# One batch-pipelined attention-and-experts kernel: mask products on VectorE, merged stack DMAs, a reordered opening

### What is the reference?

```
x  = L0_attn_x                                   # (4, 512, 128)
xn = layernorm(x)
x  = x + attn(xn) + ffn(xn)
# attn: 16 heads of 8; softmax attention inside chunks of 16 tokens, once over the
#       plain sequence and once over the sequence taken with stride 3; then Wo
# ffn:  x = x + mla(rmsnorm(x));  x = x + moe(rmsnorm(x))
# mla:  low-rank k, q, v with rope; causal softmax attention over all 512 tokens, 16 heads of 8
# moe:  one shared expert and 7 routed ones, the top 2 of a sigmoid router
```

### Which lines change?

- The four mask products per batch that GpSimd made are made by VectorE; ScalarE keeps its four.
- In batch 0 the rounding of the q side into parts moves from ScalarE and GpSimd to VectorE, and each part is stored as soon as it is rounded. The stores give each part to its terms by a broadcast on both sides; the terms are numbered in another order.
- The DRAM copy of the parts has rows for the whole stack (64 for each half, its constant rows written once at the start), so one DMA of 114 partitions fills a stack instead of two of 48. There are two DRAM buffers instead of four, a wait that goes with them, and a semaphore for each buffer.
- The opening: VectorE's and GpSimd's memsets stand ahead of the statistics; the fused weights (WF) are made before the first transpose; xr is computed straight from x, and xn after the fused weights. The first local steps stand a little earlier.
- The layout of w_mla, and with it of the partitions of k and q, has the half of the heads innermost; the tables of c_rope follow.
- The six warm-up matmuls that stood ahead of the step list stand at the step WF, now the second one.

The diff, cut to its core:

```diff
 SCALE = float(HD) ** -0.5
 NEG = -1e30
 TERMS = 6
-STORES = (((0, 3, 0), (3, 2, 0), (5, 1, 0)),
-          ((0, 3, 0), (3, 2, 1), (5, 1, 2)))
+STORES = ((slice(0, 3), slice(3, 5), slice(5, 6)), (slice(1, 6, 2), slice(0, 5, 4), slice(2, 3)))
 SLOT = 64
 SHIFT_ROW = TERMS * HD
 STACK_ROWS = SHIFT_ROW + 2
+FILL = SLOT - SHIFT_ROW
 P_RING = 2
 PT_RING = 1
 KD_PARTS = 4
 OUTPUT_AT = 3
+
+WARM = {("WF",): 6}
 
 
 def columns(widths):
 
 SPREAD = {
     "scores": [(-0.425, 4.13)],
-    "local": [(-0.349, 0.217), (0.682, 1.537), (1.566, 2.55), (2.462, 3.111)],
+    "local": [(-0.415, 0.151), (0.682, 1.537), (1.566, 2.55), (2.462, 3.111)],
     "project": [(-0.241, 0.196), (0.2, 1.358), (1.405, 2.134)],
     "stacks": [(-0.922, -0.922), (0.514, 0.514), (1.48, 1.48), (2.141, 2.141)],
     "values": [(-2.253, -2.253), (0.262, 0.262), (1.367, 1.367), (3.099, 3.099)],
...
 
     first = project(0)
     lead = [step for step in first if step == ("XT", 0, 1) or step[0] in ("MA", "MB")]
-    steps = first[:1] + lead[:1] + [("WF",)] + lead[1:] + [("ST", 0)]
+    steps = first[:1] + [("WF",)] + lead + [("ST", 0)]
     steps += [step for step in first[1:] if step not in lead] + [("KD", 0, n) for n in range(KD_PARTS)]
     at = SPREAD
 
...
         rt_sum = sb("rt_sum", [P, 2, NT])
         expert_w = sb("expert_w", [P, TILES, 8])
 
-        parts_dram = nc.dram_tensor("parts_dram", [B, 2, 2, TERMS, HD * H // 2, S], BF16, kind="Internal").ap()
+        parts_dram = nc.dram_tensor("parts_dram", [2, 2, 2, SLOT, H // 2 * S], BF16, kind="Internal").ap()
         v_dram = nc.dram_tensor("v_dram", [B, P, X, QUADS, VX], F32, kind="Internal").ap()
         rows_dram = io["c_rows"].bitcast(BF16)
...
+                for side in range(2):
+                    sp.dma_start(parts_dram[n, side, 0, SHIFT_ROW:, :],
+                                 rows_dram[FILL * side:FILL * side + FILL, :]).then_inc(rows_out, 16)
             for b in range(2):
-                for hp in range(2):
-                    row = SLOT * hp + SHIFT_ROW
-                    sp.dma_start(k_stack[b][row:row + 2, :, :],
-                                 rows_dram[0:2, :].rearrange("o (a n) -> o a n", n=S)).then_inc(k_ones_in[b], 16)
+                row = SLOT + SHIFT_ROW
+                sp.dma_start(k_stack[b][row:row + 2, :, :],
+                             rows_dram[0:2, :].rearrange("o (a n) -> o a n", n=S)).then_inc(k_ones_in[b], 16)
             for step in steps:
                 kind, b = step[0], step[1] if len(step) > 1 else 0
                 if kind == "LV" and step[2] == (QUADS - 1) // 4:
...
                                      v_dram[b, :, g, i0:i1, :].rearrange("(q k) i c -> k q (i c)", k=CHUNK)).then_inc(v_diag_in, 16)
                 if kind == "MB":
                     side = step[2]
-                    sp.wait_ge(split_ready, 2 * b + side + 1)
-                    for hp in range(2):
-                        for t0, nt, part in STORES[side]:
-                            rows = slice(SLOT * hp, SLOT * hp + SLOT)
-                            src = parts[rows, side, part:part + nt, :]
-                            if side:
-                                src = parts[rows, side, part:part + 1, :].broadcast_to((SLOT, nt, S))
-                            sp.dma_start(parts_dram[b, side, hp, t0:t0 + nt].rearrange("t p n -> p t n"),
-                                         src).then_inc(parts_out[side], 16)
+                    if b >= 2:
+                        sp.wait_ge(stacks_in[b % 2], STACK_IN * (b // 2))
+                    for part in range(3):
+                        if b or part == 2:
+                            sp.wait_ge(split_ready, 2 * b + side + 1)
+                        else:
+                            sp.wait_ge(rounded[side], part + 1)
+                        terms = STORES[side][part]
+                        nt = len(range(*terms.indices(TERMS)))
+                        for hp in range(2):
+                            to = parts_dram[b % 2, side, hp, 0:SHIFT_ROW, :].rearrange("(t d) (a n) -> (d a) t n", d=HD, n=S)
+                            sp.dma_start(to[:, terms, :], parts[hp::2, side, part:part + 1, :]
+                                         .broadcast_to((SLOT, nt, S))).then_inc(parts_out[side], 16)
                 if kind == "ST":
                     if b >= 2:
                         wait_full(sp, ("E", b - 2, GROUP_ORDER[-1], NT - 1, 0))
+                    else:
+                        sp.wait_ge(rows_out, 16 * 4)
                     for side in range(2):
                         sp.wait_ge(parts_out[side], 16 * 6 * (b + 1))
-                        for hp in range(2):
-                            src = parts_dram[b, side, hp].rearrange("t (d a) n -> (t d) (a n)", d=HD)
-                            rows = slice(SLOT * hp, SLOT * hp + SHIFT_ROW)
-                            dst = q_stack[b % 2][rows, :, :] if side else k_stack[b % 2][rows, :, :]
-                            sp.dma_start(dst.rearrange("p a n -> p (a n)"), src).then_inc(stacks_in, 16)
+                        dst = (q_stack if side else k_stack)[b % 2]
+                        src = parts_dram[b % 2, side].rearrange("h r n -> (h r) n")
+                        sp.dma_start(dst[0:SLOT + SHIFT_ROW].rearrange("p a n -> p (a n)"),
+                                     src[0:SLOT + SHIFT_ROW, :]).then_inc(stacks_in[b % 2], 16)
                 if kind == "SHIFT":
                     _, b, g = step
                     wait_drained(sp, step)
...
                 pool.wait_ge(sqrt_out, n)
 
             link(nc.gpsimd.memset(half[:], 0.5))
-            root(1, range(1))
             link(nc.gpsimd.memset(k_part[:], 0.0))
             link(nc.gpsimd.memset(q_part[:], 0.0))
             nc.gpsimd.memset(v_rows[:], 1.0).then_inc(v_rows_set, 1)
             pool.wait_ge(v_rows_set, 1)
+            root(1, range(1))
             nc.gpsimd.memset(pT_loc[:], 0.0).then_inc(pT_cleared, 1)
             pool.wait_ge(pT_cleared, 1)
 
...
                     _, b, n = step
                     if n == 0:
                         wait_drained(pool, ("LQ", b))
-                        pool.wait_ge(heads_in, 16)
                         if b:
                             wait_full(pool, ("LS", b - 1, NLU - 1))
-                    nc.gpsimd.tensor_scalar(k_diag[:, :, n, :], k_part[:], head_mask[:, n:n + 1], None,
-                                            ALU.mult).then_inc(k_diag_by_pool, 1)
-                    pool.wait_ge(k_diag_by_pool, KD_PARTS * b + n + 1)
                     top, par = divmod(n, 2)
                     rows = slice(SLOT * top, SLOT * top + SLOT)
                     to, col = q_part[rows, par ^ top], CHUNK * par
...
                     wait_drained(pool, ("LW", b))
                     link(nc.gpsimd.tensor_tensor(x[:, tb, :], x[:, tb, :], x1[:], ALU.add))
                     pool.sem_inc(summed, 1)
-                if step[0] == "MB" and step[1] == 0:
-                    side = step[2]
-                    pool.wait_ge(rounded, 2 * side + 1)
-                    nc.gpsimd.tensor_tensor(rest[:], rot[:, side, :], parts[:, side, 0, :],
-                                            ALU.subtract).then_inc(rest_ready, 1)
-                    pool.wait_ge(rounded, 2 * side + 2)
-                    pool.wait_ge(rest_ready, side + 1)
-                    nc.gpsimd.tensor_tensor(parts[:, side, 2, :], rest[:], parts[:, side, 1, :],
+                if step == ("MB", 0, 0):
+                    pool.wait_ge(rounded[0], 1)
+                    nc.gpsimd.tensor_tensor(rest[:], rot[:, 0, :], parts[:, 0, 0, :], ALU.subtract).then_inc(rest_ready, 1)
+                    pool.wait_ge(rounded[0], 2)
+                    pool.wait_ge(rest_ready, 1)
+                    nc.gpsimd.tensor_tensor(parts[:, 0, 2, :], rest[:], parts[:, 0, 1, :],
                                             ALU.subtract).then_inc(split_ready, 1)
-                    pool.wait_ge(split_ready, side + 1)
+                    pool.wait_ge(split_ready, 1)
                 if step[0] == "MB" and step[1] > 0:
                     _, b, side = step
                     n = 2 * b + side + 1
...
                     if b < 2:
                         act.wait_ge(ones_set, 2)
                     drain(step, v_mla[:, b % 2, :, :, 0:HD], bank[:].rearrange("p (i h d) -> p i h d", i=NT, h=H))
-                elif kind == "MB" and b == 0:
-                    side = step[2]
-                    act.wait_ge(rot_ready, side + 1)
-                    nc.scalar.copy(parts[:, side, 0, :], rot[:, side, :]).then_inc(rounded, 1)
-                    act.wait_ge(rest_ready, side + 1)
-                    nc.scalar.copy(parts[:, side, 1, :], rest[:]).then_inc(rounded, 1)
+                elif step == ("MB", 0, 0):
+                    act.wait_ge(rot_ready, 1)
+                    nc.scalar.copy(parts[:, 0, 0, :], rot[:, 0, :]).then_inc(rounded[0], 1)
+                    act.wait_ge(rest_ready, 1)
```

(102 more changed lines are left out.)

### What does the profiler show before the change?

How to read it: one execution, slowest core, us unless ns; L and a number is a source line. 1 busy time by engine, 2 the same in 40 slices (tenths; PEclk the granted TensorE clock), 3 DMA queues, 4 the chain that set the end, 5 groups by cost and what they waited for, 6 DMA issues and landing times.

```text
span 476.4 us, 11792 instructions
## 1 busy us (share of the span) xinstructions
PE 373.4 (78%) x4528; PEld 217.1 (46%) x4528; DVE 315.1 (66%) x960; ACT 192.6 (40%) x358; POOL 133.4 (28%) x134
## 2 busy tenths in 40 slices
PE   2661589929399998389798679788889999898894
PEld 2321255415146654236454346455444655454552
DVE  6470476826358788456787736786872688888786
ACT  5035024714356648146355614344666322122120
POOL 5159813884300049830024930000010000100000
PEclk9687589987879999879999959899999999999799
DMA  7049101105711120910305810113000000000000
GB/s 217 0 99 199 48 3 33 60 1 134 132 28 60 34 59 23 189 26 3 88 21 117 137 26 3 32 49 89 2 3 2 1 0 23 1 22 2 4 18 24
DMA packets 27270, 23.98 MB, mean 50 GB/s; under 512 B 11944, under 2 KB 25512, under 8 KB 26440
## 3 DMA queue, kind: packets, MB, share of 16 engines
q1 hardware_dynamic: 27216, 23.24, 21.8%
HBM read 13.10 MB, written 9.99 MB: 48 GB/s over the span
## 4 chain that ended last, share of the span: by engine, by line
PE 37%; DVE 32%; POOL 13%; issue 12%; ACT 3%; DMA 1%; SPq 1%; DVEq 1%; POOLq 0%; ACTq 0%
POOL k_diag L662 8%; DVE x L1088 6%; PE bank_B L1123 6%; PE bank_c L1220 6%; DVE k_diag L1068 4%; DVE k_diag L1073 4%; DVE differences L940 3%; PE bank_A L1259 3%; PE bank_B L1313 3%; PE bank_M L1166 2%; DVE s_loc L961 2%; DVE row_max L958 2%; PE bank_B L1129 2%; PE bank_M L1267 2%; PE bank_M L1244 1%
## 5 line engine op out<-in xcount | busy, mean ns | idle before, releaser
L808 ACT ACTIVATE p_mla<-bank_B 128x512 f32<-128x512 f32 (+1 forms) x176 | 96.1, 562 | 111.2 <-PE bank_B L1129 110.1
L940 DVE CUSTOM_DVE_ANT_0 differences<-masks,bank_A 128x512 bf16<-128x512 bf16 (+1 forms) x128 | 79.0, 617 | 59.0 <-PE bank_A L1106 50.1
L1123 PE MATMUL bank_B<-q_stack,k_stack 50*128 50x512 bf16 (+3 forms) x256 | 67.6, 320 | 30.8 <-issue 15.5
L1106 PE MATMUL bank_A<-k_stack,q_stack 48*128 48x512 bf16 (+3 forms) x256 | 68.2, 326 | 12.3 <-DMA q_stack<-parts_dram 9.6
L1313 PE MATMUL bank_B<-xrT,k_diag 128*128 128x512 f32 x128 | 66.4, 624 | 7.0 <-DVE k_diag L1068 6.0
L1123 PEld LDWEIGHTS bank_B<-q_stack,k_stack 50*128 50x128 bf16 x256 | 20.2, 97 | 82.3 <-issue 49.1
L1129 PE MATMUL bank_B<-masks 64*128 64x64 bf16 (+1 forms) x512 | 53.3, 211 | 0.0
L662 POOL TENSOR_SCALAR k_diag<-k_part,head_mask 128x1088 f32<-128x1088 f32 x16 | 48.7, 3042 | 10.5 <-PE bank_A L1259 8.8
L1220 PE MATMUL bank_c<-p_mla,v_mla 128*9 128x128 f32 (+3 forms) x512 | 48.5, 452 | 2.3 <-ACT p_mla L808 1.8
L1129 PEld LDWEIGHTS bank_B<-masks 64*128 64x128 bf16 x512 | 42.3, 100 | 14.6 <-issue 2.7
L608 POOL TENSOR_TENSOR nrm<-nrm,half 128x4 f32<-128x4 f32 (+2 forms) x6 | 10.0, 1659 | 133.7 <-DVE nrm L1020 128.6
(11 more groups left out here) (142 smaller groups left out, 597.0 us busy)
## 6 DMA issues: line engine op xcount, KB each, us to landing
parts_dram<-parts SPq DMA_DIRECT2D x16, 192.0 KB, 2.8
k_stack<-parts_dram SPq DMA_DIRECT2D x8, 384.0 KB, 6.3
q_stack<-parts_dram SPq DMA_DIRECT2D x8, 384.0 KB, 8.5
v_dram<-v_rows SPq DMA_DIRECT2D x4, 648.0 KB, 4.1
parts_dram<-parts SPq DMA_DIRECT2D x16, 128.0 KB, 2.8
v_diag<-v_dram SPq DMA_DIRECT2D x32, 45.0 KB, 2.1
v_diag<-v_dram SPq DMA_DIRECT2D x32, 36.0 KB, 2.0
x<-in_x SPq DMA_DIRECT2D x4, 256.0 KB, 6.5
```

Of the source, the lines that this page charges most:

```text
L808: drained_by(nc.scalar.activation(p_of(n)[:, m:m + len(heads), 0:w], src, ACT.Exp, scale=SCALE), step)
L940: drained_by(nc.vector.tensor_tensor_reduce(differences[:, 0:w], masked16[:, S - w:], bank[:, 0:w], -1.0, -NEG, ALU.add, ALU.min, dst), step)
L1106: return nc.tensor.matmul(bank_of(step)[:, n * w:(n + 1) * w], q_stack[b % 2][rows, h % 8, i * P:(i + 1) * P], k_stack[b % 2][rows, h % 8, ...
L1123: nc.tensor.matmul(bank_of(step)[:, m * w:(m + 1) * w], k_stack[b % 2][rows, h % 8, j * P:(j + 1) * P], q_stack[b % 2][rows, h % 8, j * P: ...
```

### How long did it take before?

| what | value |
|---|---|
| time, median of 3 runs (lowest to highest) | 479.27 us (476.62 to 479.85) |
| the profiled execution: time, span in the trace | 478.25 us, 476.4 us |
| busy: TensorE, VectorE, ScalarE, GpSimd | 373.4, 315.1, 192.6, 133.4 us |
| mean granted TensorE clock | 0.902 of full |
| HBM read and written | 13.10 MB, 9.99 MB |
| chain that ended last: TensorE, VectorE, GpSimd, issue | 37%, 32%, 13%, 12% |

### What did the forecast say?

The prediction took the opening to be bound by a serial chain, not an engine's throughput. From 479.3 us it took 13 (opening), 7 (batch 1) and 3 (batch 3), and added 4 (VectorE): 460 us, range 448 to 471.

### Did it help?

The kernel now needs 5.9% less time.

The changed kernel takes 451.47 us (446.88 to 455.42, 4 runs) against 478.42 us; the ratio is 0.941 with an interval of 0.932 to 0.949. It is faster, by more than forecast (460), inside the range. The profiled execution took 446.88 us, its span is 445.0 us.

A forecast was written before the change was run, and what follows sets the result against it.

The forecast's parts named there:

- The opening, counted at 13 us: Opening, up to the first local score matmul: it would start near 41.5 us instead of 54.56, a gain of 13 us.
- Batch 1, counted at 7 us: Batch 1: with mask products on VectorE, GpSimd is free some 12 us sooner, and about 7 us come through.
- Batch 3, counted at 3 us: Batch 3: the mask products' move to VectorE gains 3 us, as this batch is fuller.
- VectorE's sixteen operations: Mask products on VectorE: 1.4 us each, 22 us more work; opening and batch 1 absorb theirs, later batches lose 4 us.
- The stack transfers, counted as even: Stack loads: one DMA of 114 partitions instead of two of 48 each, counted as neither gain nor loss.
- The strongest way to the other side: Loads and stack transfers pace opening and batch turns, VectorE's 22 us land on the chain: near 485 us; slower: 0.06.

### Why the prediction held, and which terms were mis-sized

**The main cause.** The gain of 27 us is the mask products first: with them alone put back on GpSimd the changed kernel lost 15.3 us (466.8 against 451.5), and with them alone moved to VectorE the kernel before saved 13.5 (465.8 against 479.3; its two quicker executions took 462). Four products of 3.04 us and the copies between them held GpSimd for 16.6 to 16.9 us in batches 0, 1 and 3, and TensorE waited for the last q copy, in batch 0 until 54.56 us. The second cause is the transfer of the stacks: with each stack loaded by two DMAs of 48 rows again the kernel took 464.1 us. The reordered opening is third: with it undone the kernel took 455.2 us, and its trace is 6.1 us behind where the experts' weight transfers start. That mark lies behind everything that the change touches. Each of the three undone alone shows 15.7, 10.8 and 6.1 us there, 32.6 in sum, beside the 32.0 that the whole change gained. That the two are so close proves little, as the parts lean on each other: put alone into the kernel before, the products' move gained 16.8 us there and the stack loads only 4.2.

**The opening, counted at 13 us: right in mechanism.** The first local matmul was forecast near 41.5 us and started at 39.07. Of these 15.5 us 10.4 reached batch 1: its xr, the input of its k and q projection, comes at 58.02 instead of 68.40. Before, TensorE had done five global score matmuls while the first local one waited for GpSimd; now it has done two, and the others stand behind. So some 5 us of the earlier start of the local scores are other work moved past them, and the term of 13 was 2.6 too large. The local scores do pace what follows: with the products back on GpSimd the first global scores came no later (36.67 against 37.68), the local ones 6.1 us later, and batch 1's xr 6.1 too.

**Batch 1, counted at 7 us: right for the kernel before, but the size came in part from elsewhere.** GpSimd's four products there were to hold up the splitting of k and q and with it the stacks. They did: TensorE waited 8.63 us until 107.78, and with the products alone moved to VectorE the wait was 0.5 and the gain grew by 5.7 us within batch 1, from 2.3 at its xr to 8.0 at the xr of batch 2. But with the products alone put back into the changed kernel, batch 1 lost nothing: batch 1's xr is 6.1 us late, from the opening, that of batch 2 5.6, and the first turn, where TensorE waits for batch 1's stacks, 5.2. The wait stays away there, as the last local scores of batch 0, for which GpSimd's products wait, already run at 75.88 us instead of 84.04. In the whole change the lead grew by 8.7 us between the first scores and the first turn, from 10.25 to 18.95; in it are this wait, which moving the products removes and which also stays away without the move, and the wait at the turn, which shrank from 6.73 to 4.66 us. The prediction named only the products.

**Batch 3, counted at 3 us because it is fuller: the first term that was mis-sized.** Between the second turn, where TensorE waits for batch 2's stacks, and the start of the weight transfers the kernel needs 114.0 us before and 104.0 after, and 113.9 with the mask products back. GpSimd's four products there ran from 262.10 to beyond 277 us, on the chain, and the local scores of batch 3 started at 279.06; now they start at 249.12. From 262 to 279 us TensorE was busy for 11.2 of 17 us, and still 8 to 10 us of this serial chain came through.

**VectorE's sixteen operations, counted at 22 us of work and 4 lost: the second.** They take 15.2 us, the quickest 0.77 us each instead of the 1.4 estimated. The estimate scaled a row with two inputs, one of them in PSUM (687 ns for 512 columns), to an operation with a single SBUF input. The Trainium skill, VectorE: DVE Perf Modes, in the section on the perf-mode tier table, gives such an operation in fp32 two elements a cycle and one with two tensors a single one; the 774 ns for 1088 columns (0.71 ns a column) beside 687 for 512 (1.34) agree. The operations cost at most about 1 us: with the masks moved alone no stage grew by more than 0.4, and with them back on GpSimd only the stage to the first global scores was shorter, by 1.0.

**The stack transfers, counted as even: the third.** The reckoning went by bytes, which grew from 1.5 to 1.8 MB a batch. What counted is the rate: 203 GB/s in the opening of before, with all DMA engines shown busy, and 277 after. Two DMAs over all 112 rows and half of the columns kept the rate (284 GB/s, 450.6 us), two of 48 rows fell to 187 (464.1 us). The windows of the opening loads of before and after:
```profile
36.40:47.90 11.50, 1.53 (x16) 1.09 (x12) 0.00 (x0) 5.71 (x7) 10.66 (x10) 0.73 1.00 203
```
```profile
28.90:37.60 8.70, 0.00 (x0) 0.00 (x0) 6.42 (x30) 3.79 (x5) 6.17 (x8) 0.58 0.95 277
```
The Trainium skill, SBUF — State Buffer, in its section on the DMA port swizzle, says that the partitions which one transfer spans decide how many of 16 ports it reaches, and that 0 to 63 reach only eight. A half stack at 0 to 47 or at 64 to 111 then has eight, a whole one sixteen; the three rates agree.

**The sum.** 479.3 - 13 - 7 - 3 + 4 gave 460. With the stages as the marks show them, 10.2 us in the opening, 8.7 to the first turn, 3.1 to the second and 10.0 to the weights, the profiled execution is 32.0 us ahead there and 31.4 at the end. The strongest way to the other side, 485 us by transfers that pace everything, had the right suspect: the transfers did pace the opening and the turns, and the change made them faster.

**What the clock took.** In three of the eight profiled executions (before, changed, and six kernels with one part put back or put in alone) the granted clock falls to half (1.2 instead of 2.4 GHz) for 20.5 us inside the expert stage: with the masks back, with the stacks in two DMAs of 48, and with the stack loads alone. Two windows there, of the run with the masks back and then of the changed kernel (length, busy TensorE, its weight loads, VectorE, ScalarE, GpSimd, granted clock, DMA share, GB/s):
```profile
341.60:351.60 10.00, 10.00 (x74) 4.87 (x76) 1.41 (x7) 5.42 (x10) 0.00 (x0) 0.50 0.01 2
351.60:361.60 10.00, 10.00 (x39) 3.50 (x39) 1.47 (x3) 3.33 (x7) 0.00 (x0) 0.61 0.00 0
```
```profile
326.00:336.00 10.00, 9.30 (x92) 4.38 (x88) 2.12 (x8) 6.25 (x13) 0.00 (x0) 1.00 0.01 2
336.00:346.00 10.00, 10.00 (x74) 5.45 (x74) 5.48 (x14) 3.58 (x6) 0.00 (x0) 1.00 0.01 2
```
TensorE is busy without a gap at the low clock and gets through fewer matmuls. It had been busy for 8.4 to 8.6 us in the ten ahead of the drop, and for 8.6 to 8.7 in the same work in four of the executions without one. Those three need 165.1 to 166.2 us from the weights to the end, the other five 158.4 to 160.3, in a stage that no edit touched. So about 6 to 7 us of the spans of the masks put back and of the stacks in two DMAs are the clock's and not directly the edit's. The marks up to the weights are free of this drop, which is why the causes are sized by them. They are not free of the clock: from 100 to 150 us the granted clock is 0.80 in the mean before and 0.97 after, low during and behind TensorE's waits. What that costs is part of what each removed wait gave and was not taken apart. Whether the medians carry as much of the drop, and why the clock fell, stays open; the changed kernel itself took 446.88 us at a mean granted clock of 0.937 and 452.14 at 0.902.

**What is left open.** Of the 10.25 us at the first global scores, undoing the order of the opening gave back 6.2 and loading each stack by two DMAs of 48 rows 1.8. The remaining 2 us are the rounding and the stores by subtraction only. Why the first global scores came 1.0 us earlier with the products on GpSimd, though the stack loads were issued at the same time (28.84 against 28.89 us), is not shown. What the earlier local steps give alone is not either.

### What carries over to other kernels?

Look for one slow operation on a side engine in front of small copies that TensorE waits for: it can cost in several batches, also where TensorE looks well filled, though not in all (with the products put back, the stage of batch 2 lost 0.6 us). Undo a part of a change as well as trying it alone: moving the products took a wait of 8.6 us out of batch 1, and undoing the move did not bring it back. Cost a move between engines by a row with the same number of inputs and the same memories. Before counting a transfer by its bytes, look at which partitions one DMA touches: 112 rows in one DMA took less time than 96 rows in two halves, and such a gain only shows once the engine that hides it is out of the way.

### What did the hardware show that was not expected?

- The time of a stack load goes by the partitions of each single DMA: 277 to 284 GB/s over 112 partitions, whether in one DMA or two, and 187 over 48, at about the same share of busy DMA engines. In the trace's packets of 8 KB, mostly these loads, the median is 469 ns in the changed kernel and 784 with the 48-row DMAs.
- The stores of the parts in packets of 1 KB take 46 ns in the median where they read every second partition, and 72 where they read one half (the kernel before). Their effect on the time was not measured by itself.
- VectorE's mask products and GpSimd's operations slow each other. Beside the products in the opening, GpSimd's copies take up to twice as long; its timeline then, and in batch 1 where VectorE is at other work:
```profile
29.22 0.78 POOL L677 COPY q_part<-qT 64x256 f32<-64x256 f32 x1
...
72.62 0.39 POOL L677 COPY q_part<-qT 64x256 f32<-64x256 f32 x1 [1.68 <-PE bank_A L1291]
```
  VectorE's side of it in batch 2, one product that takes its usual time and one that starts with a subtraction of 1.15 us on GpSimd (164.35 and 164.38 us):
```profile
163.05 0.78 DVE L958 TENSOR_SCALAR k_diag<-k_part,head_mask 128x1088 f32<-128x1088 f32 x1
164.35 1.76 DVE L958 TENSOR_SCALAR k_diag<-k_part,head_mask 128x1088 f32<-128x1088 f32 x1
```
  The Trainium skill, SBUF — State Buffer, in its section "Who interferes with whom", tells of a pair of ports that VectorE's faster modes and GpSimd take in turns, for a whole instruction; the longer durations agree. It bears on when memsets are placed, too: VectorE's four xr operations took 2.47 us beside GpSimd's memset and addition before and take 1.11 now, computed from x and with nothing of GpSimd's beside them.
